# Moving a router's normalised chunks to other places in VectorE's program

## The edit

Of VectorE's program alone, `stage_h` is changed. The two calls of `routed_pair` leave the loop over the first three rotations. The first goes behind `norms(i, 0)`, the second behind the convolution's statistics (`conv_measured`), ahead of `weigh(i, 0)`. Everything else, and the other engines' programs, stay.

```diff
                         routed_scale(i - 2)
                     for c in range(3):
                         rope(i, c)
-                        if behind and c < 2:
-                            routed_pair(i - 2, c)
                     squares_summed(i, 0)
                     if not first:
                         variance(i - 1, 1)
                     rope(i, 3)
                     norms(i, 0)
+                    if behind:
+                        routed_pair(i - 2, 0)
                     if not first:
                         deviation(i - 1, 1)
                     squares_summed(i, 1)
...
                     masked(i, 1)
                     if more:
                         conv_measured(i, first)
+                    if behind:
+                        routed_pair(i - 2, 1)
                     weigh(i, 0, last)
                     masked(i, 2)
```

## The program it belongs to

```python
# linear attention (per image, L = 3136 tokens, h = 12, d = 16)
q = q * cos + _rotate_half(q) * sin
k = k * cos + _rotate_half(k) * sin
q = q / jnp.maximum(jnp.linalg.norm(q, axis=-1, keepdims=True), eps)
k = k / jnp.maximum(jnp.linalg.norm(k, axis=-1, keepdims=True), eps)
...
F_t = jnp.cumsum(exp_s[..., None] * kv, axis=1)
G_t = jnp.cumsum(s_i[..., None] * kv, axis=1)
H_t = jnp.cumsum(kv, axis=1)
M = alpha[..., None] * F_t + beta[..., None] * G_t + gamma[..., None] * H_t
out = jnp.einsum('blhd,blhde->blhe', q, M)
out = (out - mu) / jnp.sqrt(var + 1e-05)          # per head
h = h + out.reshape(B, L, D) @ Wo.T
# the block after it begins
x = _layernorm(h)                                  # the "normalised chunks"
logits = normed @ w_router
```

## The kernel as it stood

| | before |
|---|---|
| median of 3 runs | 5245.38 us (5240.36 to 5250.44) |
| profiled execution, its own time | 5246.76 us |
| its span | 5244.9 us |
| TensorE matmul busy | 4643.9 us (89%) |
| TensorE weight load busy | 3815.7 us (73%) |
| VectorE busy | 2905.8 us (55%) |
| ScalarE busy | 1916.7 us (37%) |
| GpSimd busy | 1550.7 us (30%) |
| mean granted TensorE clock | 0.929 |

### Profiler output for the unedited kernel

How to read it: one execution, slowest core, us unless ns; L and a number is a source line. 1 busy time by engine, 2 the same in 40 slices (tenths; PEclk the granted TensorE clock), 3 DMA queues, 4 the chain that set the end, 5 groups by cost and what they waited for, 6 DMA issues and landing times.

```text
span 5244.9 us, 144210 instructions
## 1 busy us (share of the span) xinstructions
PE 4643.9 (89%) x54006; PEld 3815.7 (73%) x54006; DVE 2905.8 (55%) x8045; ACT 1916.7 (37%) x4338; POOL 1550.7 (30%) x2206
## 2 busy tenths in 40 slices
PE   6989989898989989899888989899898989888698
PEld 6678867787667867777677877777687876676466
DVE  4346655566546664566545664466545665566432
ACT  2334443344333443344433443244433443344211
POOL 0123322233123321333223321233122332243244
PEclk9999989999999989999999989899898989898799
DMA  4001001100101001000110001000011001000233
GB/s 146 21 12 31 14 23 48 28 23 6 53 27 29 18 21 50 19 28 10 47 32 24 22 15 44 27 27 14 23 47 29 27 1 52 27 2 1 74 105 88
DMA packets 124744, 174.43 MB, mean 33 GB/s; under 512 B 6565, under 2 KB 116258, under 8 KB 122018
## 3 DMA queue, kind: packets, MB, share of 16 engines
q1 hardware_dynamic: 117794, 155.18, 9.8%
q0 software_dynamic: 6528, 13.51, 0.9%
HBM read 123.45 MB, written 45.23 MB: 32 GB/s over the span
## 4 chain that ended last, share of the span: by engine, by line
PE 59%; issue 21%; DVE 8%; POOL 7%; ACT 2%; DMA 1%; POOLq 0%; DVEq 0%; ACTq 0%; SPq 0%
PE PS L683 10%; PE PS L701 7%; PE PS L460 7%; PE PS L484 5%; PE PS L1042 3%; PE PS L923 3%; PE PS L873 2%; PE PS L452 2%; PE PS L1052 2%; PE PS L905 2%; POOL U L2294 2%; POOL qk L2255 2%; PE PS L808 2%; POOL U L2298 2%; PE PS L758 1%
## 5 line engine op out<-in xcount | busy, mean ns | idle before, releaser
L683 PE MATMUL PS<-xT,W 96*128 96x448 f32 x1344 | 555.0, 572 | 36.6 <-DVE U L1841 31.6
L2016 DVE TENSOR_TENSOR U<-PS,cq 112x384 f32<-112x384 f32 x448 | 184.0, 452 | 562.3 <-PE PS L923 562.2
L683 PEld LDWEIGHTS PS<-xT,W 96*128 96x128 f32 x1344 | 269.1, 202 | 292.0 <-issue 282.4
L484 PE MATMUL PS<-W,xs 128*112 128x192 f32 x2240 | 436.3, 347 | 45.0 <-issue 19.0
L1209 ACT ACTIVATE U<-PS,W 128x448 f32<-128x448 f32 x336 | 213.1, 634 | 655.0 <-PE PS L683 654.9
L701 PE MATMUL PS<-W,U 128*112 128x192 f32 x2688 | 450.2, 328 | 0.7 <-ACT U L1209 0.7
L701 PEld LDWEIGHTS PS<-W,U 128*112 128x112 f32 x2688 | 434.0, 177 | 3.5 <-ACT U L1209 1.8
L2005 DVE TENSOR_TENSOR U<-PS,W 112x336 f32<-112x336 f32 x896 | 392.5, 499 | 78.3 <-PE PS L873 69.3
L484 PEld LDWEIGHTS PS<-W,xs 128*112 128x112 f32 x2240 | 382.1, 188 | 66.8 <-issue 28.1
L460 PE MATMUL PS<-W,xT 96*112 96x216 f32 (+1 forms) x1792 | 373.6, 354 | 22.5 <-ACT xT L1344 21.4
L1083 ACT ACTIVATE xT<-PS 96x448 f32<-96x448 f32 x448 | 230.0, 536 | 405.0 <-PE PS L452 402.7
(11 more groups left out here) (300 smaller groups left out, 9213.8 us busy)
## 6 DMA issues: line engine op xcount, KB each, us to landing
xs<-xin SPq DMA_DIRECT2D x112, 560.0 KB, 4.2
U<-packed SPq DMA_DIRECT2D x16, 1440.0 KB, 6.5
rows<-h SPq DMA_DIRECT2D x56, 343.0 KB
out<-U SPq DMA_DIRECT2D x56, 336.0 KB, 2.9
W<-wi SPq DMA_DIRECT2D x16, 576.0 KB, 4.9
hc<-wo_e SPq DMA_DIRECT2D x16, 576.0 KB, 5.8
W<-packed SPq DMA_DIRECT2D x1, 5472.0 KB, 15.8
W<-packed SPq DMA_DIRECT2D x1, 3840.0 KB, 13.7
```

Of the source, the lines that this page charges most:

```text
L484: m = mm(o, xs[:, p, plane, (2 * j + row) * OUTW:(2 * j + row + 2) * OUTW], conv_w[:, tap, :], start=tap == 0, stop=tap == TAPS - 1, skip_ ...
L683: m = mm(PS[:, 2 + f % 4, 0:4 * T], halves["fc1"][:, k, f * 128:(f + 1) * 128], xT[:, k, :, :].rearrange("p c t -> p (c t)"), start=k == 0 ...
```

## On the chip

New time over old: 0.9958, so close to no change.

| | before | after |
|---|---|---|
| median of 9 runs each | 5248.19 us | 5224.97 us |
| range of the runs | 5228.19 to 5257.23 | 5202.92 to 5235.54 |
| ratio | 1 | 0.9958, 95% interval 0.9939 to 0.9978 |
| span of the profiled execution | 5244.9 us | 5223.1 us |
| TensorE matmul busy | 4643.9 us | 4643.9 us |

The changed kernel is faster by 0.42%, 23 us by the medians. TensorE does the same work at nearly the same clock, so what went is idle time.

The account below looks back on a forecast made before the run. The prediction took TensorE as busy for 89% of the span and held up by VectorE where the change acts. 40 quads times 0.8 us, less 0.3 us per quad, left 20 us: 5225 us, 8 times in 10 between 5200 and 5248.

Parts of the forecast that it names:

- where the time lies: Head of a linear attention quad: VectorE's late fourth rotation holds up TensorE's scores, 34.3 us in 49 waits over the kernel.
- The 0.8 us: Fourth rotation of the quad shown: without the two pairs it is bound by TensorE's product, some 0.8 us sooner.
- The 1.15 us: Head of the quad shown: time added to the last query and key product's end at about 502.6 us.
- this holds for 40 quads: Quads that lose two router pairs between rotations: 40 times 0.8 us, 32 us at most.
- The total of 34.3 us in 49 waits: TensorE's wait for VectorE's rotations before the scores, over the kernel; the only one the change shortens directly.
- the 0.3 us per quad taken off for the first pair's new place: Beside GpSimd's fourth sum: pair may end 0.3 us after the deviation, lengthening the normalised outputs' wait; leaves 0.5 us per quad.
- The way to the other side: Both pairs overrun their gaps by 0.5 us, delaying output norms and weighing; 40 times about 0.4 us lost, 5261 us; slower 0.09.
- gaps of 1.28 and 1.44: VectorE's idling for ScalarE's deviation and TensorE's outputs; each holds a pair in the clear, just misses one slowed by GpSimd.

## Afterwards

### Why the prediction came out right, and which of its steps missed

**The main cause.** A quad is four chunks of an image of 28; quads 2 to 6, numbered from 0, carry two pairs of the router's normalised chunks each. Before the change the first pair stood behind VectorE's first rotation and the second pair behind its second rotation, and in quads 3 to 5 both ran into GpSimd's additions. The first took 1.6 to 1.7 us and the second 1.34 us, where a pair in the clear takes 0.67 us. They overran the time in which VectorE waits for TensorE's products between the rotations, and the delays added up: the second rotation started 4.3 us after the quad's first product instead of 3.7, the third 6.6 instead of 5.6, the fourth 8.9 instead of 8.1, and the scores, which wait for the fourth, 10.0 instead of 9.3. The whole kernel went from 5248.19 to 5224.97 us, ratio 0.9958 (0.9939 to 0.9978).

That for the first pair the collision with GpSimd counts, and not the pair's own work, was shown with VectorE's program left as it was and GpSimd alone told to wait for that pair. The first pair fell to about 0.95 us, and quads 3 to 5 lost 0.61 to 0.63 us of their length (quad 3 from 43.07 to 42.44 us), of the 0.74 to 0.77 us that the change brought. But no one pair is the cause. Moving only the second pair, with the first still at 1.66 us in its old place, brought 0.50 to 0.55 us (quad 3 to 42.52 us). Either cure gives most of the gain, since either breaks the sum of the two delays.

**Right: where the time lies.** The prediction said that VectorE, coming late to the fourth rotation, held up TensorE's scores, that the rotation without the pairs would be bound by TensorE's product, and that the scores would start 0.8 us sooner in the quad shown. They start 0.76 us sooner there, and the scores' waits for the rotations fell from 34.3 to 13.7 us. The 0.8 us is not quite what the prediction's own figures give: the last product out at 502.6 us and 1.15 us from there to the scores make 503.75 us, 0.91 us ahead of 504.66. The 1.15 us was too short. After the change the scores start 1.31 us after the end of the last query and key product, since the rotation itself starts 0.17 us after that end. The two slips made up for each other.

**Wrong: that this holds for 40 quads.** The prediction read the 0.8 us off one quad, number 3, and multiplied by 40. By the medians it is 0.74 to 0.77 us in the 21 quads 3 to 5 of images 0 to 6, 0.42 to 0.43 us in the three of image 7, and 0.10 to 0.11 us in the 14 quads 2 and 6 of images 0 to 6, because there the first pair (0.96 to 1.01 us) got through ahead of GpSimd's sum of the first rotation; the last two, in image 7, gave 0.56 and 0.45 us. That makes 19.6 us where 32 us stood. The total of 34.3 us in 49 waits did not guard against it: it also holds waits that have nothing to do with the pairs, and 13.7 us in 42 waits remain.

**Wrong: the 0.3 us per quad taken off for the first pair's new place.** The pair was to run beside GpSimd's fourth sum and end after ScalarE's deviation was ready. It does run beside it, but takes 0.97 us where VectorE had idled 1.28, and VectorE still waited 0.39 us for the deviation. The next wait, of the output transposes for GpSimd, stayed at 22.0 to 22.1 us. With both pairs left out altogether quads 3 to 5 lasted no less in images 0 to 6 (42.33, 42.32 and 42.18 us against 42.33, 42.31 and 42.19): the loss is 0 and not 12 us.

The two misses nearly cancel: 32 less 12 made 20 us, and 19.6 less 0 is what the trace shows. The predicted 5225 us is therefore better than its reasons. That it was hit within 1 us is luck besides: the runs of the changed kernel spread from 5202.92 to 5235.54 us.

**The way to the other side**, that both pairs overrun their gaps and slow the kernel, did not come about. In images 0 to 6 the pairs take 0.97 and 0.67 us in gaps of 1.28 and 1.44. In image 7 the second pair does stand still beside GpSimd, 2.02 to 2.08 us, and still costs nothing: from TensorE's first output product to the end of the quad, quads 3 to 5 last 16.61 to 16.73 us before and 16.61 to 16.71 after.

**What stays open.** About 2 of the 21.8 us between the two spans lie outside quads 3 to 5 and the first 9 to 10 us of quads 2 and 6, where stretches of both kernels ran at different granted clocks. The times of whole kernels do not rank the variants: with the first pair one rotation later it was 5226.14 us and with the pairs left out 5225.12 us, both within the interval of the changed one, and where GpSimd waits 5239.66 us, 5.5 us less than the kernel before in the same session (5245.11), though its 24 quads 3 to 5 are 12.4 us shorter in all. No run freed both pairs of GpSimd at their old places, so it is not shown that the pairs' own 0.67 us each would cost nothing there; that a single first pair of 0.98 us costs nothing is shown.

### What to carry to other kernels

Work woven into an in-order engine between steps fed by another engine cost, in this kernel, what overran the next step's input, and two overruns in a row added up; look for the idle mark ahead of each step, and follow a delayed result also on the way that comes back through the other engines. Where VectorE and GpSimd both work in SBUF, compare the same instruction's duration at equal places of the program: one that takes 0.97 us in one iteration and 1.67 us in the next may have run into the other engine, and a wait on the one that is off the path can be nearly as good as moving the work (0.63 of 0.74 us here). Take each suspect away by itself: two of them here gave 0.63 and 0.55 us, more together than the 0.74 us of both, so neither was the cause alone. Before multiplying a gain by the number of iterations, read it in each kind of iteration: the first and last of a loop can have another phase.

### What the runs showed that was not expected

A phase of 0.3 us decides about 0.7 us: GpSimd's first sum started 3.57 us after the first product in quad 2 and 3.26 us in quad 3, and the pair beside it took 0.97 or 1.67 us. GpSimd comes later in quad 2 because its additions ahead of the sum wait for a VectorE addition (L2020), which starts 0.82 us after the first product there and 0.52 us in quad 3.

Adding a wait made quads 3 to 5 faster: 0.64 us of idle GpSimd bought 0.61 to 0.63 us per quad.

The span of one profiled execution is a poor judge of 0.3%. The kernel with the first pair one rotation later has a span of 5203.6 us at a granted clock of 0.934, the one where GpSimd waits 5244.3 us at 0.923, though their quads 3 to 5 of images 0 to 6 differ by 0.06 us at most by the medians; there the granted clock was 1.00 in both.
